# FFN row scales from a row-major copy of the weights, and a last chunk of tokens that is 512 wide for its first 24 row blocks

## What was changed

- The FFN weights come in a second time, row-major (`wf_r`, 128 output features on the partitions). GpSimd loads a quarter of a row block at a time as bf16, VectorE sums its absolute values along 1024 contiguous columns into one column of `ABSP`, and three additions at the end of attention join the quarters. The products for the scales, ScalarE's copies of them and their places in the ring of PSUM banks are gone. Signs still come from the old copy, and no longer wait for VectorE.
- In the slot of the last head's projections (`s == NH - 1`) the first eight of 16 pieces come in the first five of 20 steps, where they took ten before.
- The last two chunks of 256 tokens by 32 row blocks become 24 tiles of 512, eight of 256 for the first half of the tokens and eight for the second. There are 264 tiles where there were 288.
- The norm of the last chunk is applied per half and in five groups of 4, 7, 7, 7 and 7 row blocks: for the first half three by VectorE and two by GpSimd, between the last tiles; for the second half all by VectorE. SyncE issues the stores of these groups.

```diff
-N_TILE = 288
+N_TILE = 264
...
-            for x in pieces[i * len(pieces) // n:(i + 1) * len(pieces) // n]:
+            if s == NH - 1:
+
+                some = pieces[8 * i // 5:8 * (i + 1) // 5] if i < 5 else pieces[
+                    8 + 8 * (i - 5) // 15:8 + 8 * (i - 4) // 15]
+            else:
+                some = pieces[i * len(pieces) // n:(i + 1) * len(pieces) // n]
+            for x in some:
...
-                if i1 in (2, 9):
-                    steps.append(("abs", signed + j, i1 // 9))
-                elif i1 in (4, 11):
-                    steps.append(("sign", signed + j, i1 // 11))
-                elif i1 == 13:
-                    steps.append(("scale", signed + j))
+                if i1 in (3, 10):
+                    steps.append(("sign", signed + j, i1 // 10))
+                elif i1 in (1, 5, 8, 12):
+                    steps.append(("abs", signed + j, (1, 5, 8, 12).index(i1)))
...
-        + [("f", k, w) for w in range(32) for k in (0, 1)] + [("f", k, w) for k in (2, 3, 4) for w in range(32)])
-
-
-def tokens(stage, k):
-
-    return (k * 512, 512) if stage == "w" or k < 3 else (768 + k * 256, 256)
-
-
+        + [("f", k, w) for w in range(32) for k in (0, 1)] + [("f", 2, w) for w in range(32)]
+        + [("f", 3, w) for w in range(32)] + [("f", 4, w) for w in range(24, 32)])
+
+
+def tokens(stage, k, w=0):
+
+    if stage == "f" and k >= 3 and w >= 24:
+        return 768 + k * 256, 256
+    return k * 512, 512
+
+
+
+
+GROUPS = [(0, 4), (4, 11), (11, 18), (18, 25), (25, 32)]
+N_BY_V = (3, 5)
...
+        n = 2 if u < 224 and u % 8 == 0 else 1
+        out.append(kept[:1] + queue[:n])
+        kept, queue = kept[1:], queue[n:]
+        for m, at in enumerate(SUMS_AT[:7]):
             if at == u:
-                queue += [(m, w) for w in range(32)]
-    queue += [(8, w) for w in range(32)]
-    return out + [queue]
+                (kept if m == 6 else queue).extend((m, w) for w in range(32))
+    assert not queue + kept
...
+    WR = ea(nc.sbuf_tensor("wr", [128, D // 4], BF16))
+    ABSP = ea(nc.sbuf_tensor("absp", [128, 4 * IC], F32))
...
+    def last_blocks(w0, w1, half):
+
+        y, w = (YX, w0) if w1 <= 4 else (YF, w0 - 4)
+        return y[:, w * 512:(w + w1 - w0) * 512].rearrange("p (w s) -> p w s", w=w1 - w0)[
+            :, :, half * 256:half * 256 + 256]
...
-        def scale(w):
-            e = RING["scale", w]
-            ring_free(e)
-            t.wait_ge(v_abs, 2 * w + 2)
-            t.matmul(ring_bank(e)[:, 0:1], ABSP[:, 0:128], ONE32[:, 0:1], start=True, stop=False)
-            t.matmul(ring_bank(e)[:, 0:1], ABSP[:, 128:256], ONE32[:, 0:1], start=False,
-                     stop=True).then_inc(t_ring, 1)
...
-        def absolute(w, half):
-            v.wait_ge(l_wf, 16 * (2 * w + half + 1))
-            if w >= 1:
-                v.wait_ge(t_ring, RING["scale", w - 1] + 1)
-            v.tensor_reduce(ABSP[:, half * 128:(half + 1) * 128], WF[:].rearrange("p (c o) -> p o c", c=16),
-                            AX.X, ALU.add, apply_absolute_value=True).then_inc(v_abs, 1)
+        def absolute(w, q):
+
+            n = 4 * w + q
+            v.wait_ge(l_wr, 16 * (n + 1))
+            v.tensor_reduce(ABSP[:, q * IC + w:q * IC + w + 1], WR[:], AX.X, ALU.add,
+                            apply_absolute_value=True).then_inc(v_abs, 1)
...
-        v.wait_ge(a_ring, N_RING)
+        v.wait_ge(v_abs, 4 * IC)
         v.wait_ge(l_sp, 16)
+        v.tensor_add(CSC[:], ABSP[:, 0:IC], ABSP[:, IC:2 * IC]).then_inc(v_cs, 1)
+        v.tensor_add(ABSP[:, 2 * IC:3 * IC], ABSP[:, 2 * IC:3 * IC], ABSP[:, 3 * IC:4 * IC]).then_inc(v_cs, 1)
+        v.wait_ge(v_cs, 2)
+        v.tensor_add(CSC[:], CSC[:], ABSP[:, 2 * IC:3 * IC]).then_inc(v_cs, 1)
+        v.wait_ge(v_cs, 3)
         v.tensor_scalar(CSC[:], CSC[:], 1.0 / D, 1e-8, op0=ALU.mult, op1=ALU.max).then_inc(v_cs, 1)
-        v.wait_ge(v_cs, 1)
+        v.wait_ge(v_cs, 4)
         v.tensor_tensor(CSC[:], CSC[:], SPC[:], op=ALU.mult).then_inc(v_cs, 1)
-        v.wait_ge(v_cs, 2)
+        v.wait_ge(v_cs, 5)
...
+        def last_group(half, i):
+
+            m = 7 + half
+            y = last_blocks(*GROUPS[i], half)
+            shape = [128, GROUPS[i][1] - GROUPS[i][0], 256]
+            cols = norm_columns(m)
+            if i == 0:
+                v.wait_ge(v_mv, 4 * m + 4)
+                v.wait_ge(v_acs, LAST_OF[m] + 1)
+                v.wait_ge(a_sq, LAST_OF[m] + 1)
+            v.tensor_tensor(y, y, MEAN[1][:, cols].unsqueeze(1).broadcast_to(shape),
                             op=ALU.subtract).then_inc(v_sub, 1)
-            if w == 0:
-                v.wait_ge(a_r, 9)
-            v.wait_ge(v_sub, ITEM_NO[8, 0] + w // 8 + 1)
-            v.tensor_tensor(y, y, RSTD[0][:, 0:256].unsqueeze(1).broadcast_to([128, 8, 256]),
-                            op=ALU.mult).then_inc(v_ny, 1)
+            if i == 0:
+                v.wait_ge(a_r, m + 1)
+            v.wait_ge(v_sub, N_ITEM + half * N_BY_V[0] + i + 1)
+            v.tensor_tensor(y, y, RSTD[1][:, cols].unsqueeze(1).broadcast_to(shape), op=ALU.mult).then_inc(v_grp, 1)
...
+            if u >= N_TILE - 6 and (u - N_TILE + 6) % 2 == 0:
+                last_group(0, (u - N_TILE + 6) // 2)
         add_squares(N_TILE - 1)
         moments(8)
-        for w in range(0, 32, 8):
-            last_items(w)
+        for i in range(N_BY_V[1]):
+            last_group(1, i)
...
-            s.wait_ge(v_abs, n + 1)
+            s.wait_ge(l_wf, 16 * (n + 1))
             if n >= 1:
                 s.wait_ge(l_sgst, 16 * n)
             s.activation(SG[:], WF[:], AF.Sign, saturate=False).then_inc(a_sgn, 1)
-
-        def scale(w):
-            e = RING["scale", w]
-            s.wait_ge(t_ring, e + 1)
-            s.copy(CSC[:, w:w + 1], ring_bank(e)[:, 0:1]).then_inc(a_ring, 1)
...
+        for half in range(2):
+            for i, (w0, w1) in enumerate(GROUPS):
+                if i < N_BY_V[half]:
+                    y.wait_ge(v_grp, half * N_BY_V[0] + i + 1)
+                else:
+                    y.wait_ge(g_grp, half * (5 - N_BY_V[0]) + i - N_BY_V[half] + 1)
+                y.dma_start(out=o_out[w0:w1, :, 1536 + half * 256:1792 + half * 256].rearrange("w p s -> p w s"),
+                            in_=last_blocks(w0, w1, half)).then_inc(l_out, 16)
...
-                g.wait_ge(v_abs, n)
...
+        def weight_rows(n):
+
+            if n >= 1:
+                g.wait_ge(v_abs, n)
+            g.dma_start(out=WR[:], in_=i_wr[n // 4][:, n % 4 * 1024:(n % 4 + 1) * 1024]).then_inc(l_wr, 16)
+
+        weight_rows(0)
...
+            elif x[0] == "abs" and x[1:] != (31, 3):
+                weight_rows(4 * x[1] + x[2] + 1)
...
-        def last_store(w):
-            g.wait_ge(v_ny, ITEM_NO[8, 0] + w // 8 + 1)
-            g.dma_start(out=o_out[w:w + 8, :, 1792:2048].rearrange("w p s -> p w s"),
-                        in_=YF[:, 6144 + w * 256:6144 + (w + 8) * 256].rearrange("p (w s) -> p w s", w=8)
-                        ).then_inc(l_out, 16)
...
+        def last_group(half, i):
+
+            m = 7 + half
+            w0, w1 = GROUPS[i]
+            cols = norm_columns(m)
+            g.wait_ge(v_mv, 4 * m + 4)
+            g.wait_ge(v_acs, LAST_OF[m] + 1)
+            g.wait_ge(a_sq, LAST_OF[m] + 1)
+            y, shape = last_blocks(w0, w1, half), [128, w1 - w0, 256]
+            g.tensor_tensor(y, y, MEAN[1][:, cols].unsqueeze(1).broadcast_to(shape), op=ALU.subtract).then_inc(g_sub, 1)
+            g.wait_ge(a_r, m + 1)
+            g.wait_ge(g_sub, half * (5 - N_BY_V[0]) + i - N_BY_V[half] + 1)
+            g.tensor_tensor(y, y, RSTD[1][:, cols].unsqueeze(1).broadcast_to(shape), op=ALU.mult).then_inc(g_grp, 1)
 
         for u in range(N_TILE):
             if u < 192:
                 tile_store(u)
             for m, w in ITEMS[u]:
                 item_store(ITEM_NO[m, w], m, w)
-        for w in range(0, 32, 8):
-            last_store(w)
+        for half in range(2):
+            for i in range(N_BY_V[half], 5):
+                last_group(half, i)
...
+        "wf_r": np.ascontiguousarray(L0_ffn_weight.reshape(IC, 128, D)),
```

More of the change, by code:

```diff
@@ L146 @@
 STEPS = schedule()
-RING = {x: i for i, x in enumerate(x for x in STEPS if x[0] in ("score", "den", "turn", "scale"))}
+RING = {x: i for i, x in enumerate(x for x in STEPS if x[0] in ("score", "den", "turn"))}
 N_RING = len(RING)
 LATE = ([("w", k, w) for w in range(32) for k in (0, 1)] + [("w", k, w) for w in range(32) for k in (2, 3)]
-        + [("f", k, w) for w in range(32) for k in (0, 1)] + [("f", k, w) for k in (2, 3, 4) for w in range(32)])
-def tokens(stage, k):
-    return (k * 512, 512) if stage == "w" or k < 3 else (768 + k * 256, 256)
+        + [("f", k, w) for w in range(32) for k in (0, 1)] + [("f", 2, w) for w in range(32)]
[6 more added lines that the diff above has]
+N_BY_V = (3, 5)
 TILE_NO = {x: u for u, x in enumerate(LATE)}
@@ L174, in norm_items @@
 def norm_items():
```

(144 more changed lines are left out.)

## The program it belongs to

```python
# attention, per sequence
q = x @ wq.T; k = x @ wk.T; v = x @ wv.T        # then rotary positions on q and k
attn = softmax(q @ k.T / sqrt(128), causal) @ v
x = layernorm(x + attn @ wo.T)
# FFN with signs of the weights
row_scale = clip(mean(abs(weight), axis=1), 1e-08, None)      # one number per output feature
binary_weight = sign(weight / row_scale[:, None])
out = einsum('bsi,oi->bso', x, binary_weight)
out = out * row_scale * scale_param
x = layernorm(x + nan_to_num(out, posinf=1e6, neginf=-1e6))
```

## Baseline

| what | value |
| --- | --- |
| time, median of 3 runs | 3861.13 us (3848.64 to 3864.44) |
| profiled execution, its own time | 3855.35 us |
| its span, slowest core | 3853.8 us (cores 3838.6 to 3853.8) |
| TensorE products busy | 3680.7 us, 96% |
| TensorE weight loads busy | 1787.0 us, 46% |
| VectorE busy | 2445.5 us, 63% |
| ScalarE busy | 1198.7 us, 31% |
| GpSimd busy | 670.8 us, 17% |
| data moved by DMA | 558.67 MB, mean 145 GB/s |
| VectorE sums of absolute values, 128x2048 bf16 | 64 of 3660 ns, 234.2 us |

### Profiler output for the unedited kernel

One profiled execution on the slowest core, in us unless ns is written; L12 is line 12 of the kernel. 1 busy time (PEld: TensorE's weight loads), 2 busy tenths in 40 slices (PEclk: granted clock), 3 DMA queues, 4 the chain that ended last, 5 costly groups with the idle time before them and its releaser, 6 DMA issues.

```text
span 3853.8 us, 59949 instructions; the slowest of 8 cores (3838.6 to 3853.8 us)
## 1 busy us (share of the span) xinstructions
PE 3680.7 (96%) x18340; PEld 1787.0 (46%) x18340; DVE 2445.5 (63%) x3600; ACT 1198.7 (31%) x1859; POOL 670.8 (17%) x1070
## 2 busy tenths in 40 slices
PE   4899999999999999999979999999999999999896
PEld 1344444444444444444434444444444444444785
DVE  0377887878878788786873333345445656577876
ACT  0045445554454545545550000111111111100110
POOL 4012221221222212221220000111111111111120
PEclk8899999999999999999999999999999999999998
DMA  9744544444443534443274444588996667588875
GB/s 150 118 86 81 99 80 88 82 90 91 89 91 70 96 74 89 79 80 72 56 228 159 153 152 153 175 229 239 235 222 171 200 196 205 157 261 257 251 228 167
DMA packets 198632, 558.67 MB, mean 145 GB/s; under 512 B 25136, under 2 KB 52272, under 8 KB 183088
## 3 DMA queue, kind: packets, MB, share of 16 engines
q0 software_dynamic: 65952, 251.73, 30.2%
q1 hardware_dynamic: 132368, 303.11, 28.3%
HBM read 538.53 MB, written 184.03 MB: 187 GB/s over the span
## 4 chain that ended last, share of the span: by engine, by line
PE 83%; DMA 6%; DVE 5%; issue 3%; ACT 1%; SPq 1%; another core or an unknown queue 1%; POOL 0%; DVEq 0%; ACTq 0%; POOLq 0%
PE pj L387 31%; PE sr L484 25%; PE pj L484 12%; PE sr L413 6%; PE pv L431 5%; DMA out<-ny 3%; DMA xtb<-xt 1%; PE sr L376 1%; SPq L850 1%; DVE tf L623 1%; PE pj L376 1%; DVE yfb L694 1%; DMA xl<-yf_scr 1%; PE sr L440 1%
## 5 line engine op out<-in xcount | busy, mean ns | idle before, releaser
L387 PE MATMUL pj<-xtb,ws 128*128 128x512 bf16 x5760 | 1347.6, 380 | 3.6 <-DVE qt L551 3.4
L387 PEld LDWEIGHTS pj<-xtb,ws 128*128 128x128 bf16 x5760 | 559.7, 98 | 651.6 <-issue 12.3
L484 PE MATMUL sr<-xtb,sgb 128*128 128x512 bf16 (+1 forms) x3456 | 605.1, 337 | 5.9 <-DMA sgb<-sgn_scr 5.7
L484 PE MATMUL sr<-xtb,ws 128*128 128x512 bf16 x2688 | 585.2, 380 | 0.0
L753 ACT ACTIVATE pb<-sr 128x1024 bf16<-128x1024 f32 x384 | 389.2, 1020 | 292.3 <-PE sr L413 161.6
L484 PEld LDWEIGHTS sr<-xtb,sgb 128*128 128x128 fp8e4 x3456 | 339.5, 98 | 269.2 <-issue 10.3
L573 DVE TENSOR_TENSOR acc<-acc,pb 128x512 f32<-128x512 f32 (+1 forms) x512 | 337.5, 659 | 118.7 <-ACT pb L753 56.5
L484 PEld LDWEIGHTS sr<-xtb,ws 128*128 128x128 bf16 x2688 | 263.4, 98 | 318.9 <-issue 3.0
L413 PE MATMUL sr<-qt,kt 128*128 128x512 bf16 (+3 forms) x1280 | 340.6, 348 | 24.0 <-ACT pb L750 10.8
L810 ACT ACTIVATE sq<-xa 128x512 f32<-128x512 f32 x192 | 121.3, 632 | 774.2 <-DVE xa L640 515.4
L576 DVE TENSOR_TENSOR acc<-acc,pb 128x512 f32<-128x512 f32 (+2 forms) x544 | 313.3, 576 | 59.1 <-DVE acc L573 3.2
(11 more groups left out here) (103 smaller groups left out, 3015.0 us busy)
## 6 DMA issues: line engine op xcount, KB each, us to landing
ws<-wo_scr SPq DMA_DIRECT2D x64, 1024.0 KB, 6.4
sgb<-sgn_scr SPq DMA_DIRECT2D x128, 512.0 KB, 6.2
wf<-wf_s POOLq DMA_DIRECT2D x64, 512.0 KB, 5.5
wo_scr<-wo_s POOLq DMA_DIRECT2D x32, 1024.0 KB, 15.7
xn<-xt SPq DMA_DIRECT2D x128, 256.0 KB, 5.6
xa_scr<-xa POOLq DMA_DIRECT2D x128, 256.0 KB, 6.1
xl<-xa_scr SPq DMA_DIRECT2D x128, 256.0 KB, 6.8
y_scr<-ny POOLq DMA_DIRECT2D x128, 256.0 KB, 6.8
```

The source lines that it names most:

```text
L387: mm = t.matmul(proj_bank(tile), WS[n % 2][:, c * 128:(c + 1) * 128], rows(ch, c), start=(c == 0), stop=(c == IC - 1))
L484: mm = t.matmul(LATE_BANKS[u % 6][:, 0:width(u)], strip(n)[:, c * 128:(c + 1) * 128], rows(k, c, stage), start=(c == 0), stop=(c == IC - 1))
```

## Measured

Slower: a run takes 2.4% more time than it did.

| what | before | after |
| --- | --- | --- |
| time, median of 6 runs | 3852.07 us (3848.29 to 3864.44) | 3948.37 us (3928.57 to 4187.03) |
| ratio after to before | | 1.0244, 95% interval 1.0219 to 1.0268 |
| spans of the 8 cores | 3838.6 to 3853.8 us | 3893.9 to 3935.9 us |
| profiled execution, its own time | 3855.35 us | 3937.45 us |

The change costs 2.4%, about 94 us. The ratio, as all ratios here, is taken over undisturbed executions alone; in 4187.03 us, four cores ran at a lower granted clock. The forecast was 3833 us.

The account below looks back on a forecast made before the run. The prediction took TensorE to bound the kernel nearly throughout, 96% of the span. Its terms, 17 + 9 + 3 - 1 = 28 us gained, led from 3861 to 3833 us, range 3812 to 3855.

Parts of the forecast that it names:

- Scales: Attention stage: dropping the pair of one-column scale products in each of 32 row blocks gains 17 us of TensorE time.
- The 23 us: Scale products between projection pieces: 0.73 us per pair, 32 times, before anything is taken off for other waits.
- the part taken off for other waits: Scale products: some of the 23 us would only become another wait, so 17 us was taken.
- Attention output: TensorE's single wait for the attention rows: loads started five steps earlier gain 9 of 13.6 us.
- Last chunk: End of the FFN: 24 tiles of 512 columns gain 1.9 us, with fewer waits for sign strips 3 us.
- Tail: After the last tiles: first half's group of seven costs 2 us, a smaller last store returns 1; 1 us lost.
- The strongest way to slower: GpSimd awaits each VectorE sum ahead of its masks: 128 times 0.5 us, 64 us lost, 3897 us; slower had chance 0.06.

## Afterwards

### Why the prediction was wrong

The main cause of the slowdown is the latency of 128 loads of 256 KB into one buffer. Each is issued only when the sum before it is done and is wanted three or four steps later; behind copies of 1 MB in GpSimd's queue it kept VectorE waiting for up to 20.7 us, and TensorE stood still behind VectorE, for masks that GpSimd made late (71.5 us, before 1.2) and for VectorE's own sums of the softmax weights (26.6 us, before 3.4). With one load made instead of 128, and every sum and GpSimd's wait for it kept, attention went from 1893.0 to 1800.7 us, so the loads cost 92 us there. With two smaller buffers, issuing the same bytes one sum earlier took attention from 1870.1 to 1813.9 us, 56 us less.

- Scales, forecast 17 us gained; 60 us of attention were lost. The gain was there, and larger: without the loads attention took 1800.7 us, before 1832.8, so 32 us. The step that failed is the sentence that VectorE "gets four short contiguous sums for two strided ones of 3.66 us and has slack", with nothing put down for the loads that the short sums need. It priced the sums and not the way their data comes. VectorE was busy 63% of the span before, but it works in order, and of the 187 us that it now stood idle in front of the sums, TensorE felt some 93 in its waits for masks and for VectorE.
- The size of that gain was read from one pair of products, 0.73 us, taken 32 times. The trace of the kernel before shows three kinds of pair, and a gap of 0.73 us, which is that of 13 of them, also holds a product of the softmax denominators:

```profile
1046.30 0.38 PE L440 MATMUL sr<-accb,one 128*128 128x512 bf16 x1
```

Without that product such a pair costs about 0.7 us, a pair behind which the products go on at once (15 of 32) 0.37 us, and the other four 3.1 us, as TensorE there waits for ScalarE, which took its signs late because they waited for VectorE's long sum:

```profile
404.02 1.91 ACT L780 ACTIVATE sg<-wf 128x2048 fp8e4<-128x2048 bf16 x1 [5.00 <-DVE absp L587]
...
407.10 0.35 PE L456 MATMUL sr<-one,absp 128*128 128x1 f32 x2 [2.04 <-ACT pb L753]
```

That adds up to about 27 us, an estimate from the gaps of all 32 pairs; the other 5 of the 32 us are not traced. The 23 us were near by the luck of an average, and the part taken off for other waits was not needed.

- Attention output, the loads of the attention rows started five steps earlier: forecast 9 of 13.6 us gained. Right: the wait went to 0.3 us on the slowest core, and the output projection from 894.8 to 885.6 us (886.9 with the scales put back).
- Last chunk, 24 tiles of 512 columns for 48 of 256: forecast 3 us gained. The wider tiles gave about that: the FFN took 918.8 us before, and 916.1 with the scales put back and GpSimd's passes of the last norm cut to 4 columns. The step that was missing is what these passes do to VectorE beside them: with them whole the FFN took 926.3 us, 10 more. In the kernel after four of VectorE's additions took 3.1 to 4.2 us for 0.43; SyncE, in order behind VectorE's sums, then issued a sign strip late, and TensorE stood 7.9 us for it in the last eight tiles.
- Tail, the norm and stores behind the last product: forecast 1 us lost. It was 4.3, of which 1.3 went with GpSimd's passes.
- The strongest way to slower, 3897 us, was GpSimd, in order, waiting for each sum ahead of its masks, 0.5 us of TensorE's time for each of 128. It named the right engines and the wrong wait. With every such wait in place and one load only, TensorE waited 2.4 us for masks. The waits are harmless while the sums are on time, and carry the delay on when a load is late.
- The clock added to it. From 200 to 210 us, with TensorE idle since 189 us in the stall of 21.5 us, it was granted at 0.50, which is 1.2 GHz of 2.4; from 215 us, with TensorE at work again, it was back at 1.00. Between, from 211.21 us, 16 projection products took 4.63 us where they usually take 3.62. Over 200 to 500 us the mean was 0.98 before and 0.94 after, with TensorE busy 286.9 us of the 300 before and 265.1 after; and the 5760 projection products took 1366.7 us where they took 1347.6, on the slowest core of each. As an estimate from that, some 19 us came behind TensorE's stalls, on top of them. Windows of the kernel after (start and end, length, then PE, PEld, DVE, ACT and POOL busy, clock, DMA share, GB/s):

```profile
200.00:210.00 10.00, 0.00 (x0) 0.00 (x0) 2.60 (x3) 0.07 (x1) 0.80 (x2) 0.50 0.61 85
...
215.00:220.00 5.00, 5.00 (x26) 2.41 (x25) 3.09 (x7) 2.48 (x4) 1.45 (x3) 1.00 0.60 79
...
200.00:500.00 300.00, 265.14 (x1243) 120.56 (x1244) 204.37 (x301) 135.53 (x197) 67.83 (x102) 0.94 0.62 98
```

Not explained: the start, 166.1 us before, took 169 to 171 in every kernel with the change's other parts, the one without the new copy of the weights too.

### What to carry to other kernels

Price a new load by its latency in the queue that it joins, and not by its bytes alone: find what is issued just before it, and how long its consumer, and all that stand behind the consumer in order, can do without it. With one buffer that is refilled after use, slack in busy time is no protection; one more load in flight was worth 56 us here, for the same bytes. Whether the loads would have come in time through another engine's queue was not measured. And before work is given to GpSimd beside VectorE, look at whether VectorE's operations there read two operands from SBUF.

### What the runs showed of the hardware

- A 256 KB load in GpSimd's queue landed in 5.3 us at the median and in 16.0 us right behind a weight strip and a copy of 1 MB each. The Trainium skill, "DMA: Bandwidth & Descriptors", section "Two DMAs through the same engine are not ordered", says that within one queue of one DMA engine the descriptors start in order. The trace agrees as far as landings tell: these three, issued at 904.72, 905.27 and 906.17 us, landed 9.1, 14.0 and 16.0 us later, in the order of their issue.
- VectorE's additions with both inputs in SBUF ended with GpSimd's pass beside them (3.10, 3.94 and 4.19 us for 0.43, 3.60 in one more case; the passes took 3.96 to 4.15), while its operation with a PSUM input kept its 0.48 us. The Trainium skill, "SBUF — State Buffer", section "Who interferes with whom", says that a VectorE instruction with two SBUF inputs contends with a GpSimd instruction that reads SBUF, and calls the ports that the two share an exclusive lock. The trace agrees: the operations that came second took seven to ten times their usual length.
- A sum of absolute values over contiguous columns took 1.215 us for 1024 elements, 1.19 ns each; the strided one took 3.66 us for 2048, 1.79 ns each.
